# Attention probabilities turned in five pieces of 128 and multiplied with a block matrix of values, with work moved off VectorE

## What was changed

- The exponentials of the 8 heads stand side by side (616 columns, padded to 640) and are turned in five pieces of 128 columns, not in eight of 77. A piece holds parts of two or three heads.
- The values come from the host as a matrix in which each piece has its heads' 33 columns (32 values and a one) at the right rows and zeros elsewhere: 396 columns per batch, loaded in two DMAs. GpSimd no longer copies the values.
- ScalarE copies 128x640 turned probabilities out of PSUM, where it copied 77x1024.
- The normalized rows for the router are written by ScalarE, where VectorE wrote them.
- The ones under the selection matrix are written by GpSimd; the counts' operands are bf16.
- VectorE's small root steps are placed between the mask addition and the maximum, and the roots of the tile groups 2 and 3 are taken together. The statistics come ahead of the division.

```diff
-        PT = WK[0:KV, 1232:2256]
+        SSW = WK[:, 0:1280].rearrange("p (a c) -> p a c", a=2)
+        SS = SSW[:, :, 0:NH * KV].rearrange("p a (h k) -> p a h k", h=NH)
+        PT = WK[:, 1280:1920]
+        VB = MEM[:, 12288:12288 + B * VCOL[5]].rearrange("p (b c) -> p b c", b=B)
...
             def turn_probs(i):
-                for h in range(NH):
-                    t = e.transpose(PB[0:KV, 4 + h // 4, (h % 4) * P:(h % 4 + 1) * P], SS[:, i % 2, h, :], ident)
+                for c in range(5):
+                    t = e.transpose(PB[:, 4 + c // 4, (c % 4) * P:(c % 4 + 1) * P], SSW[:, i % 2, c * P:(c + 1) * P], ident)
...
             def values(i):
-                for h in range(NH):
-                    t = e.matmul(PB[:, 6, h * 33:h * 33 + 33], PT[:, h * P:(h + 1) * P], VA[:, i // 2 % 2, h, :],
-                                 start=True, stop=True)
+                for c in range(5):
+                    t = e.matmul(PB[:, 6, HEADS[c][0] * 33:(HEADS[c][-1] + 1) * 33], PT[:, c * P:(c + 1) * P],
+                                 VB[:, i // 2, VCOL[c]:VCOL[c + 1]], start=(c == 0), stop=(c == 4), skip_group_check=True)
@@ ScalarE's program
+            def router_rows(i):
+                q.wait_ge("norm2", i // 4)
+                e.activation(XNA[:, i, 0:D], X[:, i, :], ACT.Identity, bias=BX[:, i:i + 1],
+                             scale=RS[:, i:i + 1]).then_inc(*q.mark("xnb", i))
@@ VectorE's program
-            def router_rows(i):
-                q.wait_ge(*ready2[i // 4])
-                e.tensor_scalar(XNA[:, i, 0:D], X[:, i, :], MV[:, i, 0:1], RS[:, i:i + 1], ALU.subtract,
-                                ALU.mult).then_inc(*q.mark("xnb", i))
...
-                    e.memset(SELA, 1.0).then_inc(*q.mark("att_v"))
...
-            def scores(i):
+            def scores(i, all_):
-                tick(2)
+                tick(5)
+                if all_:
+                    finish()
                 q.wait_ge("s1", i)
                 q.wait_ge("s2", i - 1)
                 e.tensor_reduce(M8[:], s, AX.X, ALU.max).then_inc(*q.mark("mx", i))
-                tick(2)
...
-                    4: [(job_mark, 1)], 5: [(first_norm, 2)], 6: [(job_cnt, 0), (job_cstat, 0)],
+                    4: [(job_mark, 1)], 5: [(first_stats, 2), (first_norm, 2, 2)], 6: [(job_cnt, 0), (job_cstat, 0)],
@@ GpSimd's program
+            e.memset(SELA, 1.0).then_inc(*q.mark("set", "sela"))
@@ the SyncE queue
+            e.dma_start(VB[:, 0:2, :], vb[:, 0:2, :]).then_inc(*q.land("in_v0"))
```

More of the change, by code:

```diff
@@ L88 @@
     "patch_sums": ("row", "cnt", "dp"),
-    "patch_prep": ("att_v", "plb", "b7", "mk", "sel", "hp", "norm1", "xnb", "lgc", "trb"),
+    "patch_prep": ("att_v", "plb", "b7", "mk", "sel", "hp", "norm1", "norm2", "lgc", "trb"),
+    "row_copies": ("xtr", "xnb"),
     "first_slots": ("mm", "pr0", "slot0", "tab"),
@@ L200, in reach @@
         pass
+SPANS = [(c, h, max(KV * h, P * c) - P * c, max(KV * h, P * c) - KV * h,
+          min(KV * (h + 1), P * (c + 1)) - max(KV * h, P * c))
+         for c in range(5) for h in range(NH) if KV * h < P * (c + 1) and P * c < KV * (h + 1)]
+HEADS = [[h for c, h, *_ in SPANS if c == j] for j in range(5)]
+VCOL = [33 * sum(len(h) for h in HEADS[:j]) for j in range(6)]
 BLOCKS = (35, 36, 37, 38, NBLK)
@@ L266, in after_blocks, with build @@
             down1(what - 1)
-def build(nc, x, ctxt, mask, plT, b0, gate0, w0, w0s, winT, b_in, g_res, g_init, gate1, e_bias, w1, consts, out):
+def build(nc, x, ctxt, vb, mask, plT, b0, gate0, w0, w0s, winT, b_in, g_res, g_init, gate1, e_bias, w1, consts, out):
     xd = x.rearrange("b (s p) d -> p (b s) d", p=P)
@@ L329, in build @@
         SELA = R16[0:KV + 1, 2048:4096]
-        SS = WK[:, 0:2 * NH * KV].rearrange("p (a h k) -> p a h k", a=2, h=NH)
-        PT = WK[0:KV, 1232:2256]
+        SSW = WK[:, 0:1280].rearrange("p (a c) -> p a c", a=2)
+        SS = SSW[:, :, 0:NH * KV].rearrange("p a (h k) -> p a h k", h=NH)
+        PT = WK[:, 1280:1920]
         OT = WK[:, 2256:2512].rearrange("p (h d) -> p h d", h=NH)
         KB = WK[:, 2512:3744].rearrange("p (b c h k) -> p b c h k", b=2, c=2, h=4)
-        VA = WK[0:KV, 3744:4272].rearrange("k (b h d) -> k b h d", b=2, h=NH)
+        VB = MEM[:, 12288:12288 + B * VCOL[5]].rearrange("p (b c) -> p b c", b=B)
         XN = WK[:, 4272:4784].rearrange("p (a d) -> p a d", a=2)
@@ L344, in build @@
         MK = A[:, 2520:2536].rearrange("p (k b) -> p k b", k=2)
-        MKB = A[:, 2540:2540 + 16 * KV].rearrange("p (k b j) -> p k b j", k=2, b=B)
+        CT2B = A[:, 3200:3456].bitcast(BF16)
+        MKB = A[:, 2540:2540 + 8 * KV].bitcast(BF16).rearrange("p (k b j) -> p k b j", k=2, b=B)
         CS = A[0:KV, 3780:3780 + 6 * B].rearrange("k (b s) -> k b s", b=B)
@@ L449, in job_cnt @@
                 q.wait_ge("mk", 1)
+                q.wait_ge("set", "ct2")
                 if k == 0:
@@ L455, in job_cnt @@
                         t = e.matmul(PB[0:KV, 7, (b % 2) * S:(b % 2 + 1) * S], MKB[:, c, b, :],
-                                     CC[:, CT2 + c * S:CT2 + (c + 1) * S], start=(c == 0), stop=(c == 1))
+                                     CT2B[:, c * S:(c + 1) * S], start=(c == 0), stop=(c == 1))
                 t.then_inc(*q.mark("cnt", k))
@@ L499, in turn_probs @@
                 q.wait_ge("pt", i - 1)
-                for h in range(NH):
-                    t = e.transpose(PB[0:KV, 4 + h // 4, (h % 4) * P:(h % 4 + 1) * P], SS[:, i % 2, h, :], ident)
+                q.wait_ge("set", "pad")
+                for c in range(5):
+                    t = e.transpose(PB[:, 4 + c // 4, (c % 4) * P:(c % 4 + 1) * P], SSW[:, i % 2, c * P:(c + 1) * P], ident)
                 t.then_inc(*q.mark("tp", i))
@@ L505, in values @@
                 q.wait_ge("pt", i)
-                q.wait_ge("va", i // 2)
+                q.wait_ge(f"in_v{min(i // 4, 1)}")
                 q.wait_ge("o1", i - 1)
-                for h in range(NH):
-                    t = e.matmul(PB[:, 6, h * 33:h * 33 + 33], PT[:, h * P:(h + 1) * P], VA[:, i // 2 % 2, h, :],
-                                 start=True, stop=True)
+                for c in range(5):
+                    t = e.matmul(PB[:, 6, HEADS[c][0] * 33:(HEADS[c][-1] + 1) * 33], PT[:, c * P:(c + 1) * P],
+                                 VB[:, i // 2, VCOL[c]:VCOL[c + 1]], start=(c == 0), stop=(c == 4), skip_group_check=True)
                 t.then_inc(*q.mark("pv", i))
@@ L838, in normed @@
             def normed(i):
-                q.wait_ge("norm1", i // 4)
+                q.wait_ge("norm1", (0, 1, 3, 3)[i // 4])
                 q.wait_ge("tq", i - 2)
@@ L862, in turned_probs @@
                 q.wait_ge("pv", i - 1)
-                e.activation(PT, PB[0:KV, 4:6, :].rearrange("p u c -> p (u c)"), ACT.Copy).then_inc(*q.mark("pt", i))
+                e.activation(PT, PB[:, 4:6, :].rearrange("p u c -> p (u c)")[:, 0:5 * P], ACT.Copy).then_inc(
+                    *q.mark("pt", i))
             def turned_rows(i):
@@ L894, in act_program @@
                     patches(n - 13)
+                for i in ROWS.get(n, ()):
+                    router_rows(i)
             def turned_x(n):
@@ L1084, in stats @@
                 means.append(q.last)
-            behind, ready2 = [], {}
+            behind = []
             def tick(n=1):
@@ L1095, in finish, with norm_steps @@
                     tick()
-            def norm_steps(g, after, first):
-                a, b = 4 * g, 4 * g + 4
+            def norm_steps(g, after, first, n=1):
+                a, b = 4 * g, 4 * (g + n)
                 q.wait_ge(*after)
@@ L1105, in norm_steps @@
                 yield from rsqrt_steps(VE[:, a:b], RS[:, a:b], "att_v")
-                t = ready2[g] = q.last
+                t = q.last
+                yield 0
+                q.wait_ge(*t)
                 if first:
-                    yield 0
-                    q.wait_ge(*t)
                     e.tensor_scalar(R2[:, a:b], RS[:, a:b], float(DH) ** -0.5, None, ALU.mult).then_inc(*q.mark("att_v"))
@@ L1112, in norm_steps, with first_stats @@
                     e.scalar_tensor_tensor(BX[:, a:b], MV[:, a:b, 0], -1.0, R2[:, a:b], ALU.mult, ALU.mult).then_inc(
-                        *q.mark("norm1", g))
-            def first_norm(g):
+                        *q.mark("norm1", g + n - 1))
+                else:
+                    e.scalar_tensor_tensor(BX[:, a:b], MV[:, a:b, 0], -1.0, RS[:, a:b], ALU.mult, ALU.mult).then_inc(
+                        *q.mark("norm2", g))
+            def first_stats(g):
                 raw = []
@@ L1126, in first_norm @@
                     means.append(q.last)
-                behind.append(norm_steps(g, q.last, True))
+            def first_norm(g, n=1):
+                first_stats(g + n - 1)
+                behind.append(norm_steps(g, q.last, True, n))
             local = {}
@@ L1155, in job_mark @@
```

(36 more changed lines are left out.)

## What the kernel has to compute

```python
x = x + attention(layernorm(x), ctx)       # 8 heads: softmax(Q K^T / sqrt(32) + mask) V, 77 keys
x = x + experts_0(layernorm(x))            # 8 experts, top 2, and a shared one
x = x + depool(rmsnorm(x) @ W_in, ctx)     # rows of ctx chosen by counts of patch lengths
x = x + experts_1(layernorm(x))            # 32 experts, top 6, and shared ones
```

## Baseline

| what | value |
|---|---|
| time, median of 3 runs | 781.07 us (778.6 to 782.87) |
| the profiled execution | 779.04 us, its span 777.2 us |
| TensorE busy over the span | 701.6 us (90%) |
| VectorE busy over the span | 428.1 us (55%) |
| 26 to 45 us: VectorE, TensorE busy | 18.02, 16.55 us of 19.00 |
| 64 to 85 us: VectorE, TensorE busy, granted clock | 19.59, 19.87 us of 21.00, 0.83 |
| 118 to 128 us: VectorE, TensorE busy, granted clock | 7.26, 9.04 us of 10.00, 0.50 |
| 144 to 203 us: TensorE busy, granted clock | 59.00 us of 59.00, 1.00 |

### Its profile

One profiled execution on the slowest core, in us unless ns is written; L12 is line 12 of the kernel. 1 busy time (PEld: TensorE's weight loads), 2 busy tenths in 40 slices (PEclk: granted clock), 3 DMA queues, 4 the chain that ended last, 5 costly groups with the idle time before them and its releaser, 6 DMA issues.

```text
span 777.2 us, 14499 instructions
## 1 busy us (share of the span) xinstructions
PE 701.6 (90%) x4686; PEld 624.4 (80%) x4686; DVE 428.1 (55%) x1638; ACT 273.5 (35%) x604; POOL 308.2 (40%) x328
## 2 busy tenths in 40 slices
PE   3798998999999999999999989898876999989845
PEld 3677887999999999999999979765544899978733
DVE  4999967523323242355584458456521666667823
ACT  2654542222121111132312322242422677767610
POOL 1332420671010101110036503553774477777770
PEclk9998895999999999999999999999989899999978
DMA  8999996226776776765587846363767777788976
GB/s 244 403 304 262 258 251 171 87 108 221 232 247 209 231 215 228 258 226 169 182 270 276 266 156 209 112 226 126 213 207 236 243 244 251 230 328 296 352 256 239
DMA packets 93246, 179.60 MB, mean 231 GB/s; under 512 B 9825, under 2 KB 54966, under 8 KB 93022
## 3 DMA queue, kind: packets, MB, share of 16 engines
q1 hardware_dynamic: 77760, 137.05, 57.2%
q0 software_dynamic: 13344, 38.68, 13.2%
q10 hardware_dynamic: 2046, 2.71, 1.2%
HBM read 132.45 MB, written 65.62 MB: 255 GB/s over the span
## 4 chain that ended last, share of the span: by engine, by line
PE 69%; DVE 14%; DMA 6%; issue 5%; POOL 3%; ACT 2%; SPq 1%; DVEq 1%; POOLq 0%; ACTq 0%
PE PB L586 23%; PE PB L624 14%; PE PB L600 4%; PE PB L784 4%; PE PB L793 4%; PE PB L730 4%; POOL rows_out L1889 3%; DMA MEM<-rows_out 2%; PE PB L744 2%; PE PB L772 2%; PE PB L651 2%; PE PB L509 2%; DMA X<-in_x 2%; PE PB L568 1%; DVE WK L1210 1%
## 5 line engine op out<-in xcount | busy, mean ns | idle before, releaser
L586 PE MATMUL PB<-XT,MEM 128*128 128x128 f32 x1584 | 185.2, 276 | 2.2 <-issue 2.2
L586 PEld LDWEIGHTS PB<-XT,MEM 128*128 128x128 f32 x1584 | 180.8, 192 | 2.7 <-issue 2.5
L1841 POOL DMA_INDIRECT sorted_y<-WK x36 | 34.4, 956 | 242.8 <-DVE WK L1439 241.9
L1850 POOL DMA_INDIRECT rows_in<-MEM x96 | 93.7, 976 | 45.7 <-issue 28.5
L624 PE MATMUL PB<-MEM,WK 128*128 x432 | 99.5, 380 | 0.0
L624 PEld LDWEIGHTS PB<-MEM,WK 128*128 128x128 f32 x432 | 79.5, 191 | 9.5 <-issue 0.2
L899 ACT ACTIVATE XT<-PB 128x256 f32<-128x256 f32 x52 | 19.8, 381 | 146.0 <-PE PB L568 146.0
L1889 POOL DMA_INDIRECT rows_out<-WS,MEM x58 | 57.1, 985 | 32.0 <-issue 15.5
L793 PE MATMUL PB<-MEM,WK 128*128 x228 | 59.5, 384 | 7.4 <-DVE WK L1778 6.9
L1889 POOL DMA_INDIRECT rows_out<-MEM x56 | 54.3, 969 | 17.1 <-issue 15.5
L908 ACT ACTIVATE WK<-PB 128x640 f32<-128x640 f32 x36 | 25.3, 703 | 83.4 <-PE PB L586 83.3
(11 more groups left out here) (278 smaller groups left out, 1264.6 us busy)
## 6 DMA issues: line engine op xcount, KB each, us to landing
MEM<-in_w SPq DMA_DIRECT2D x36, 896.0 KB, 7.2
rows_in<-in_consts SPq DMA_DIRECT2D x32, 600.0 KB, 12.4
MEM<-in_w SPq DMA_DIRECT2D x36, 512.0 KB, 3.9
MEM<-rows_in SPq DMA_DIRECT2D x58, 300.0 KB, 4.0
MEM<-rows_out SPq DMA_DIRECT2D x16, 768.0 KB, 8.4
MEM<-in_w SPq DMA_DIRECT2D x32, 256.0 KB, 3.5
MEM<-in_w SPq DMA_DIRECT2D x2, 3072.0 KB, 19.8
sorted_x<-MEM SPq DMA_DIRECT2D x1, 5070.0 KB, 39.9
```

The costliest lines, as they stand in the source:

```text
L586: t = e.matmul(o[:, to:to + P], UPW[m][i % (3 - m)][:, k, c * P:(c + 1) * P], XT[:, n % 2, k, :], start=(k == 0), stop=(k == 1))
L1841: e.indirect_dma_start(out=DY, out_offset=bass.IndirectOffsetOnAxis(ap=DEST[:, i:i + 1], axis=0), in_=YS[:, i % 2, :], in_offset=None).the ...
L1850: e.indirect_dma_start(out=DX1, out_offset=bass.IndirectOffsetOnAxis(ap=SLOT1[:, i, j:j + 1], axis=0), in_=XR[:, i, :], in_offset=None).th ...
```

## Timing with the edit

The kernel now needs 1.0% less time.

The changed kernel takes 774.24 us (median of 9 runs, 772.5 to 777.84) where the kernel before takes 782.95 us (9 runs, 778.6 to 785.25): a ratio of 0.990, 95% interval 0.9875 to 0.9926, so 5.8 to 9.8 us less. The profiled execution took 776.99 us, its span is 775.2 us.

What follows compares the result with a forecast made beforehand. In the first 128 us VectorE was taken to bound up to about 85 us, then TensorE to about 116. Gains 10 + 6 - 1 = 15 us, less 2 for new waits, gave 768 us, range 761 to 777.

Steps and rivals of the forecast that it cites:

- 2 to new waits: Whole forecast: 2 us taken off the gain for reliefs that turn into new waits between engines.
- VectorE, 10 us in the stretch it bounds: Up to about 85 us: ones 1.8 us, unblocked root steps 5.2, one root chain fewer 1.7, row copies 1.5; about 10.
- The slow root step: VectorE's small root multiplication, 0.81 us against 0.16 in the next step, taken as held up by the GpSimd subtraction beside it.
- 8 x 0.65 = 5.2 us: VectorE's stretch: long root steps placed ahead of the maximum no longer meet GpSimd's subtraction, gaining 5.2 us.
- TensorE, 6 us for five tiles at 1.2 us: Stretch up to about 116 us: fewer product passes save 0.74 us and fewer turnings 0.47 per tile; 6 us over five tiles.
- The 2.0 and 1.24 us per tile: TensorE's assumed times per tile before the change: 2.0 us for the product with the values, 1.24 us for turning.
- The end, 1 us lost to ScalarE's row copies: Last tiles: ScalarE writes rows besides copying turned rows, and one more small VectorE step is needed; about 1 us lost.
- 1.6 MB more loaded early: Early loads: named among the points against the change, with no time of its own given.
- The strongest way to slower: TensorE, less densely used, falls to the 0.50 clock; its remaining 17 us become about 35, eating VectorE's 10 us: 783 us.

Runs made afterwards that it cites:

- the relief alone: The changed kernel with eight turned heads, values copied by GpSimd and no block matrix, leaving VectorE's lightened work: 778.88 us against 783.02 before, ratio 0.994.

## Afterwards

### Why the prediction was right in its direction and too high in its size

Forecast were 768 us (761 to 777), 13 us less than 781: 10 from VectorE, 6 from TensorE, 1 lost at the end and 2 to new waits. Measured were 774.24 us where the kernel before took 782.95 in the same comparison, 5.8 to 9.8 us less. The two engines were rightly named. But in the traces the attention ends only 3.9 us sooner. By that alone the time would be about 779 us (an estimate, 782.95 - 3.9), outside the range, so that it fell inside is in part luck.

**The cause.** The main cause of the gain that the traces show is VectorE's relief: moved alone, it brought the last router logits 4.5 us sooner, and the kernel took 778.88 us where the kernel before took 783.02. With the five pieces alone it took 778.38 us, but its logits came only 0.7 us sooner: it gained 3.9 us behind tile 12 and lost 2.5 at the start and 0.8 in tiles 0 to 12. Together the two have the logits 3.9 us sooner and not 13, mainly because two losses were not in the sum. The load ahead of the rows of x makes the start 2.5 us later. And the relief was ordered so that the last tile's maximum waits for a chain of root steps: TensorE, which the pieces leave with less work, then idles for 1.62 us, and in both profiles of the changed kernel its clock falls to 1.2 GHz there and stays low to the end of the drain (the stretch from the last tile's mask addition to its logits). The drain takes 25.8 us, where it took 23.3 before and 20.7 with the pieces alone. With that one chain moved behind the division it took 20.6 us, and the kernel 770.1 us (ratio 0.981 for 0.990).

In the kernel before, a slow root step lasts as long as the GpSimd subtraction beside it (two timelines, VectorE's and GpSimd's):

```profile
57.12 1.20 DVE L1048 TENSOR_TENSOR RT<-RI 128x4 f32<-128x4 f32 x1
...
57.08 1.22 POOL L1811 TENSOR_TENSOR WK<-WK,M 128x616 f32<-128x616 f32 x1 [3.67 <-DVE M L1217]
```

The steps of the forecast, one by one:

- *VectorE, 10 us in the stretch it bounds: right in kind, a little high.* Moved alone, the relief took 8.6 us from tiles 0 to 12 (62.6 us for 71.2). The slow root step was rightly read as held up by GpSimd: placed ahead of the maximum, its average fell from 813 to 163 ns. The Trainium skill (SBUF — State Buffer, SBUF: two separate sides) says that VectorE, in instructions with two SBUF inputs among others, and GpSimd share a pair of ports that one of them holds for a whole instruction while the other waits; the trace agrees, with steps of 1.20 us beside a GpSimd subtraction of 1.22. The 8 x 0.65 = 5.2 us for these steps came near by two errors against each other. Five of the eight were held up, by 1.04 us each, and only four of them ahead of 85 us: 4.2 us. Left out were three other steps of the chain that GpSimd held up there (1.21 us at 23.04, 0.72 at 45.30 and 59.00, for 0.16): 2.2 us. Nor was it counted that other VectorE work came to lie beside GpSimd's. One 616-column addition (L1169) beside the subtraction went from 0.80 to 1.69 us, and the eight products for the patch sums (L1215) beside its additions, behind 82 us, from 0.59 to 0.75 us each, together 2.2 us.
- *TensorE, 6 us for five tiles at 1.2 us: the term that was sized worst.* With the pieces alone it gave 1.3 us in tiles 12 to 15 and 2.6 in the drain; in the changed kernel 1.6 in tiles 12 to 15, and in the drain its gain was lost. The 2.0 and 1.24 us per tile were averages that hold passes at half clock. At full clock, from the start of a group of passes to the start of the next, the product went from 1.79 to 1.15 us and the turning from 0.91 to 0.55, so 1.0 us a tile. That is what came out in two of the three steps from tile 12 to 15, 4.48 and 4.40 us for 5.58 and 5.40; the first took 4.92 for 4.37.
- *The end, 1 us lost to ScalarE's row copies: wrong in cause and size.* The drain lost 2.5 us. The row copies stayed with ScalarE in the kernel with the roots moved, and its drain took 20.6 us, 2.7 less than the kernel before. What was not priced is the chain of root steps ahead of the last maximum. Its full cost shows only together with the pieces: in the one profile with the relief alone the same chain stands there, TensorE idles for 0.62 us, the clock holds until about 111 us, and the drain takes 24.0 us. No run isolates what the row copies cost by themselves, or the 2 us taken off for new waits.
- *1.6 MB more loaded early, priced at nothing: missed.* Standing ahead of the rows of x, the first part of the load delayed the second group's statistics from 15.81 to 18.28 us. Issued behind the rows, it let them begin at 16.08 us. In time this was not told apart: 773.98 and 773.84 us with the load moved, for 774.24.
- *The strongest way to slower, TensorE at the 0.50 clock:* it happened, but from 103 us on and not from 85. By two executions of the kernel with the load moved, whose drains took 22.0 us where the clock held behind the gap and 26.0 where it fell, it cost about 4 us and not the whole gain.

What stays open: in the traces the changed kernel leads by 3.9 and 3.8 us at the last logits, in the two pairs of profiles, while the times say 5.8 to 9.8. With the relief alone the lead at the logits (4.5 us) and in time (4.1) agree; with the pieces alone they do not (0.7 and 4.6). From the logits on, the profiles of all these kernels agree for 331 us, and behind that they differ by up to 8 us, those of one kernel by 2 to 4, so no profile shows where the other 4 or 5 us come from. Executions of the changed kernel in which the clock stays up would by the estimate above be about 4 us faster; such an execution was seen with the load moved (768.25 us in all, against 776.8 in another execution of that same kernel), but in neither profile of the changed kernel itself.

### What to carry to other kernels

When work is moved out of one engine's way, look at where the pipeline drains: there a chain that was harmless between two tiles delays the last one, and TensorE's idle time can cost more in clock than in waiting (here an estimated 3.8 us for 1.4). Such a loss can need both halves of a change: with either half alone it hardly showed. Price passes per tile from a stretch at the clock that the stretch will have, not from an average over the whole stage. Put a new load behind the loads that the first instructions wait for: here 396 KB ahead of them made the start 2.5 us later in the trace, though the times did not tell it apart.

### What the runs showed of the hardware

A gap of 1.62 us in TensorE's work was followed by 1.2 GHz in one execution and by five more microseconds at 2.4 GHz in another execution of the same kernel (24 or 40 matmuls in the same five microseconds). The Trainium skill (TensorE: Matmul & The Clock Gate, What's actually happening) says that the throttle follows how busy TensorE has been of late and knows two levels; the stretches here agree on the levels, 1.00 and 0.50, with values between only where the level changed inside a stretch. Behind the gap the clock fell in both profiles of the changed kernel and in one of two with the load moved behind the rows of x. In the two kernels with the root chain behind the division, which do not have the gap, it was 1.00 up to about 106 and 104 us, 9 us into their drains.

A VectorE step on 128x4 numbers took 1.20 us beside a GpSimd subtraction of 1.22 us and 0.16 us where it met none.
